# Tile 0 of x loaded from a second queue, and the scale of A computed ahead of tile 0's statistics

## Chip, cores and metric

The kernel runs on one Trainium2 chip, on 8 cores at once. The metric is the device time in microseconds (us) of the slowest core. A profile shows one execution; its engines are PE (TensorE, matmul), DVE (VectorE), ACT (ScalarE), POOL (GpSimd) and SP (SyncE, which only issues DMAs here).

## What is computed

The input x is (2, 2048, 2048), float32: two batch entries, channels, positions.

```python
x = L0_attn_x
xn = _layernorm(x, axis=-1)
s = _L0_attn_ref(xn)      # attention between the two batch entries of each position, plus xn
g = _silu(_L0_ffn_ref(xn, W_base, b_base, W_router, b_router, lora_A, lora_B))
x = x + s * g
```

`_L0_ffn_ref` is `xn @ W_base.T + b_base` plus a mixture of 8 LoRA experts of rank 16: `h = xn @ lora_A`, weights by a sparsemax of the router's logits, `h * weights @ lora_B`.

## The kernel before

Each core computes a quarter of the channels and a half of the output positions. Its own rows are 8 tiles of 128 rows by 2048 positions (tiles 0 to 7); 24 more tiles (8 to 31) are read only for sums over channels that the attention needs. A tile has two halves of 1024 positions: "own" (xo) and "rest" (xr).

For each own tile DVE or ACT computes mean and variance (`stats` on DVE: four chunks of 512 positions, then an aggregation into `mv`, line 954), POOL makes the reciprocal deviation of them (`factors`, lines 529 to 547), DVE (tile 0) or ACT (the others) normalises the tile in place, PE transposes it (`transposes`, line 1332), and ACT and DVE split the transposed tile into a high and a low float16 part (yt_hi, yt_lo). The matmuls `base` (lines 1467 to 1470) and `hidden` (lines 1352, 1354) need these parts.

A (the LoRA matrices lora_A, a_t, 1 MB in two transfers of 512 KB, 4 KB to a row) and the router (r_t, 64 KB, 512 bytes to a row) lie in the buffer g. They are split into float16 parts too, and for this they get a power of two as a scale, from the sum of their squares: PE multiplies them with themselves (`gram_aug(0)`, `gram_aug(1)`, line 1364, the last of them waits for r_t), DVE sums the two diagonals (`gram_sum_aug`, line 958), PE adds over the partitions (`total_aug`, lines 1388 and 1389, semaphore s_sum), DVE makes the scale (`scales(0, 2, ...)`, lines 978 to 989, semaphore s_scale). ACT waits for that scale with `aug_hi(0)` (lines 644 and 645), the first computing instruction on its queue.

`warm(n, ...)` (line 1444) issues n matmuls on constants whose result nobody reads; with a semaphore as its argument it first waits for it. They stand between the first steps on PE.

The order on each engine is written out by hand. SP's queue begins with A's second and first half, r_t, and the four quarters of tile 0 (`load_first(h, part)`: half h, chunk `part`, 128 rows of 2 KB, 256 KB). Each quarter has its own semaphore: s_xo[0] and s_xr[0] for chunk 0 of either half, s_x0[0] and s_x0[1] for chunk 1. Behind them come tile 1, lora_B and the weights. DVE's queue begins with `gram_sum_aug`, `stats(0, 0)` (waits for s_xo[0] and s_x0[0]), `scales(0, 2, ...)`, `stats(0, 1)` (waits for s_xr[0] and s_x0[1]), `aug_lo(0)`, `normalise(0)`. PE's queue begins:

```python
warm(30)
gram_aug(0)
gram_aug(1)
warm(10, s_xo[0], 16)
total_aug()
pe.wait_ge(s_ident, 1)
warm(12, s_xr[0], 16)
warm(10, s_mv, 1)         # then 20 more, and transposes(0, 0)
```

Of the kernel before, what the change touches and what calls it, by code (L numbers as in the profile page):

```python
# [15 lines left out]
def build(nc, x_nat, w_t, a_t, r_t, lora_b, bias_t, b_router, x_t, out_t):  # L16
# [8 lines left out]

    TILES, P, L = x_nat.shape
    OB, _, KB, _ = w_t.shape
    PAIRS = TILES // 2
    C = PAIRS * P
# [3 lines left out]
    HL = OB * P  # L33
    CH = 512
# [30 lines left out]
    with ExitStack() as ctx:  # L65
# [3 lines left out]
        def sem(name):  # L69
            return ctx.enter_context(nc.semaphore(name))  # L70
# [76 lines left out]
        s_xo = [sem(f"s_xo{k}") for k in range(XRING)]  # L147
        s_xr = [sem(f"s_xr{k}") for k in range(RESTRING)]
        s_x0 = [sem(f"s_x0_{h}") for h in range(2)]
# [52 lines left out]
        def own_cols(t):  # L202
            return xo[:, t % XRING, :]

        def rest_cols(t):
            return xr[:, t % RESTRING, :]

        def chunks(t, size):

            return [part[:, c:c + size] for part in (own_cols(t), rest_cols(t)) for c in range(0, HL, size)]  # L210
# [50 lines left out]
        def gram_bank(b=None):  # L261

            return z[1][:, 0:2 * P] if b is None else (z[2][:, 0:P], z[1][:, 2 * P:3 * P])[b]

        def sums(first, last):

            return (red if first < 2 + 3 * GRAMS else hb[:, 2 * AUG:CH])[:, first:last]
# [41 lines left out]
        def _(sp):  # L309
            def load_own(t):  # L310
                before = t - XRING
                if before >= 0:
                    wait_own_free(sp, before)
                    if before < OWN:
                        sp.wait_ge(s_tp, tp_index(before, NQ - 1) + 1)
                sp.dma_start(own_cols(t), x_nat[t][:, 0:HL]).then_inc(s_xo[t % XRING], 16)

            def load_first(h, part):

                cols = slice(part * CH, (part + 1) * CH)  # L320
                place = (own_cols(0), rest_cols(0))[h][:, cols]
                sp.dma_start(place, x_nat[0][:, h * HL:(h + 1) * HL][:, cols])\
                    .then_inc(((s_xo[0], s_xr[0])[h], s_x0[h])[part], 16)

            def load_rest(t):
                before = t - RESTRING
                if 0 <= before < OWN:
                    sp.wait_ge(s_tp, tp_index(before, NQ - 1) + 1)
                elif before >= 0:
                    wait_stats(sp, before)  # L330
                sp.dma_start(rest_cols(t), x_nat[t][:, HL:L]).then_inc(s_xr[t % RESTRING], 16)
# [8 lines left out]
            def load_a(j):  # L340
                ks = slice(j * KB // 2, (j + 1) * KB // 2)
                sp.dma_start(a_raw[:, ks, :], a_t[:, ks, :]).then_inc(s_a[j], 16)
                if j == 0:
                    sp.dma_start(r_raw, r_t).then_inc(s_r, 16)
# [29 lines left out]

            load_a(1)
            load_a(0)
            load_first(0, 0)
            load_first(1, 1)
            load_first(0, 1)
            load_first(1, 0)  # L380
            load_own(1)
            load_rest(1)
            load_b(0)
# [254 lines left out]
        def _(act):  # L638
            a = nc.scalar.activation

            def aug_hi(j):
                if j == 0:
                    act.wait_ge(s_scale, 1)
                    a(a_hl[:, :, 0, ER:AUG], r_raw, ACT.Copy, scale=scale[:, 1:2])
                a(a_hl[:, 4 * j:4 * j + 4, 0, 0:ER], a_raw[:, 4 * j:4 * j + 4, :], ACT.Copy, scale=scale[:, 0:1]).then_inc(s_ahi, 1)
# [116 lines left out]
            def exponentials():  # L762
                act.wait_ge(s_arg, 1)
                a(ex[:, :], ex[:, :], ACT.Exp).then_inc(s_exp, 1)

            aug_hi(0)
            aug_hi(1)
            aug_hi(2)
            aug_hi(3)
            row_sums(1)  # L770
# [165 lines left out]
        def _(dve):  # L936
            v = nc.vector

            def stats(t, half):

                slot = t % BNRING
                if half == 0:
                    if done := len([k for k in range(t + 1 - BNRING) if k not in ACT_STATS]):
                        dve.wait_ge(s_mv, done)
                    dve.wait_ge(s_xo[t % XRING], 16 * (t // XRING + 1))
                else:
                    dve.wait_ge(s_xr[t % RESTRING], 16 * (t // RESTRING + 1))
                for c in range(half * HL // CH, (half + 1) * HL // CH):
                    if t == 0 and c % 2:
                        dve.wait_ge(s_x0[half], 16)  # L950
                    v.bn_stats(bn[:, slot, c, :], chunks(t, CH)[c])  # L951
                if half:
                    dve.drain()
                    v.bn_aggr(mv[:, t, :], bn[:, slot, :, :]).then_inc(s_mv, 1)  # L954

            def diagonal(gram, col):

                return v.scalar_tensor_tensor(out=junk_g[:, :], in0=gram, scalar=1.0, in1=ident[:, :], op0=ALU.mult,
                                              op1=ALU.mult, accum_out=ssq[:, col:col + 1])

            def gram_sum_aug():
                dve.wait_ge(s_ident, 1)
                dve.wait_ge(s_gram, 1)
                diagonal(gram_bank()[:, 0:P], 0)
                dve.drain()
                diagonal(gram_bank()[:, P:2 * P], 2).then_inc(s_gsum, 1)
# [6 lines left out]
            def scales(e, count, unscale_exp):  # L973

                c = slice(e, e + count)
                dve.wait_ge(s_sum, e if e else 1)
                if e < 2:
                    v.tensor_scalar(tot[:, c], sums(0, 2), 2.0 ** -100, None, ALU.max)
                elif e < 2 + GRAMS:
                    v.tensor_copy(tot[:, c], sums(3 * e - 4, 3 * e - 3))  # L980
                else:
                    v.tensor_reduce(tot[:, c], sums(3 * e - 4, 3 * e - 1), AX.X, ALU.add)
                dve.drain()
                v.tensor_scalar(half_exp[:, c], tot[:, c].bitcast(U32), 0xFE * EXP, None, ALU.bitwise_and)
                dve.drain()
                for k, exponent in enumerate(unscale_exp):
                    one = slice(e + k, e + k + 1)
                    v.tensor_scalar(unscale_u[:, one], half_exp[:, one], 0.5, float(exponent * EXP), ALU.mult, ALU.add)
                v.tensor_scalar(scale_u[:, c], half_exp[:, c], -0.5, float(204 * EXP), ALU.mult, ALU.add).then_inc(s_scale, 1)  # L989
# [143 lines left out]
                v.tensor_tensor(y, y, xt_place(f)[:, cols], ALU.add).then_inc(s_ov, 1)  # L1133

            gram_sum_aug()
            stats(0, 0)
            scales(0, 2, [64, 42])
            stats(0, 1)
            aug_lo(0)
            normalise(0)  # L1140
# [178 lines left out]
        def _(pe):  # L1319
# [42 lines left out]
            def gram_of(out, block, start, stop):  # L1362
                block = high_halves(block)
                return mm(out, block, block, start=start, stop=stop)  # L1364

            def gram_aug(j):
                pe.wait_ge(s_a[j], 16)
                out = gram_bank()
                for k in range(j * KB // 2, (j + 1) * KB // 2):
                    gram_of(out[:, 0:P], a_raw[:, k, :], k == 0, k == KB - 1)  # L1370
                if j == 1:
                    pe.wait_ge(s_r, 16)
                    gram_of(out[:, P:2 * P], g[:, 4, 0:KB * E], True, True).then_inc(s_gram, 1)
# [12 lines left out]
            def total_aug():  # L1386
                pe.wait_ge(s_gsum, 1)
                mm(sums(0, 1), ones[:, :], ssq[:, 0:1], start=True, stop=True)
                mm(sums(1, 2), ones[:, :], ssq[:, 2:3], start=True, stop=True).then_inc(s_sum, 1)
# [49 lines left out]
            def warm(n, *ready):  # L1439

                if ready:
                    pe.wait_ge(*ready)
                for _ in range(n):
                    mm(z[0][:, 0:2 * P], warm_f16[:, 0:P], warm_f16[:, :], start=True, stop=True)  # L1444
# [38 lines left out]
            warm(30)  # L1483
            gram_aug(0)
            gram_aug(1)
            warm(10, s_xo[0], 16)
            total_aug()
            pe.wait_ge(s_ident, 1)
            warm(12, s_xr[0], 16)
            warm(10, s_mv, 1)  # L1490
# [189 lines left out]
```

## Time and profile before

| | us |
|---|---|
| median of 3 runs | 256.47 (256.32 to 256.92) |
| the profiled execution | 256.91 |
| its span on the slowest core | 255.1 |
| its span on the fastest core | 251.7 |

| engine | busy us (share of the span) |
|---|---|
| PE | 245.1 (96%) |
| DVE | 197.5 (77%) |
| ACT | 177.2 (69%) |
| POOL | 131.8 (52%) |

The span runs from the first to the last instruction of a core. Times in the rows are microseconds from the span's start unless marked ns. "Granted clock" is the share of PE's full clock (2.4 GHz) that the chip let it have: 1.00 or 0.50. "From issue to landing" is the time from the start of a DMA instruction to its last semaphore update.

### The profile page before, as it was taken

To read this page: it belongs to the slowest core of one execution; us is meant where nothing else is said; L and a number is where in the kernel's file an instruction comes from. 1 tells how busy PE (TensorE), PEld (TensorE's weight loads), DVE (VectorE), ACT (ScalarE), POOL (GpSimd) and SP (SyncE) were. 2 spreads that over 40 slices of the span, in tenths; PEclk is the share of its full clock that TensorE was granted. 3 is DMA by queue.
4 is the path that set the end of the run, shared out by engine and by line. 5 is a ranking of instruction groups with operands and counts; after the bars stand their busy time and mean duration, and the time that the engine had idled before them with its cause. 6 is when DMAs were issued, how large, how long until landed. Compare 5 with 4: busy or idle time off the path is not lost.

```text
span 255.1 us, 4876 instructions; the slowest of 8 cores (251.7 to 255.1 us)
## 1 busy us (share of the span) xinstructions
PE 245.1 (96%) x1702; PEld 149.9 (59%) x1702; DVE 197.5 (77%) x373; ACT 177.2 (69%) x307; POOL 131.8 (52%) x225
## 2 busy tenths in 40 slices
PE   8379999999999999999999999999999999999994
PEld 5268999999789754444344343444344444444594
DVE  0067999999999889799897992979984277996571
ACT  2039979898688789976694799938937879235521
POOL 2002334057730423628796873574774905999900
PEclk9769999999999999999999999999999999999999
DMA  6999999991799463996879979589629400029644
GB/s 139 190 334 292 307 207 260 292 319 69 191 155 407 137 148 83 259 294 229 175 268 283 315 210 316 168 212 327 202 36 293 167 3 0 3 44 348 205 146 166
DMA packets 17736, 52.30 MB, mean 205 GB/s; under 512 B 2224, under 2 KB 2864, under 8 KB 17712
## 3 DMA queue, kind: packets, MB, share of 16 engines
q1 hardware_dynamic: 17712, 51.99, 69.6%
q8 instruction: 14, 0.23, 0.4%
q14 instruction: 10, 0.08, 0.1%
HBM read 47.78 MB, written 4.19 MB: 204 GB/s over the span
## 4 chain that ended last, share of the span: by engine, by line
PE 91%; DMA 4%; DVE 1%; POOL 1%; SPq 0%; issue 0%; DVEq 0%; ACT 0%; POOLq 0%
PE z L1467 22%; PE z L1470 21%; PE z L1469 21%; PE hb L1352 6%; PE tp L1332 6%; DMA xo<-x_nat 4%; PE red L1424 3%; PE hb L1354 3%; PE z L1444 2%; PE z L1478 1%; PE z L1480 1%; PE z L1479 1%; PE z L1364 1%; PE tp L1470 0%; PE tp L1467 0%
## 5 line engine op out<-in xcount | busy, mean ns | idle before, releaser
L1470 PE MATMUL z<-yt_hi,w_lo 128*128 128x512 f16 (+2 forms) x320 | 103.7, 334 | 0.0
L1469 PE MATMUL z<-yt_lo,w_hi 128*128 128x512 f16 (+2 forms) x320 | 103.7, 334 | 0.0
L1467 PE MATMUL z<-yt_hi,w_hi 128*128 128x512 f16 (+2 forms) x320 | 102.9, 334 | 0.0
L565 POOL TENSOR_TENSOR xo<-xo 128x1024 f32<-128x1024 f32 x16 | 37.5, 2364 | 31.0 <-DVE xo L1109 19.4
L1467 PEld LDWEIGHTS z<-yt_hi,w_hi 128*128 128x128 f16 x320 | 31.1, 99 | 28.3 <-issue 3.4
L1470 PEld LDWEIGHTS z<-yt_hi,w_lo 128*128 128x128 f16 x320 | 31.3, 98 | 25.3
L1469 PEld LDWEIGHTS z<-yt_lo,w_hi 128*128 128x128 f16 x320 | 31.3, 98 | 24.2
L529 POOL TENSOR_SCALAR ve<-mv 128x2 f32<-128x2 f32 (+1 forms) x20 | 7.2, 358 | 59.2 <-DVE mv L954 49.9
L951 DVE BATCH_NORM_STATS2 bn<-xo 128x6 f32<-128x512 f32 x48 | 30.1, 674 | 3.8 <-DMA xo<-x_nat 3.8
L951 DVE BATCH_NORM_STATS2 bn<-xr 128x6 f32<-128x512 f32 x48 | 30.3, 673 | 0.0
L1107 DVE SCALAR_TENSOR_TENSOR xo<-xo,rstd 128x1024 f32<-128x1024 f32 x12 | 19.3, 1606 | 9.1 <-ACT xo L727 9.1
L1012 DVE SCALAR_TENSOR_TENSOR w_lo<-w_raw,scale,w_hi 128x1024 f16<-128x1024 f32 (+1 forms) x20 | 23.1, 1165 | 3.7 <-ACT w_hi L673 3.6
L673 ACT ACTIVATE w_hi<-w_raw,scale 128x1024 f16<-128x1024 f32 (+1 forms) x20 | 19.0, 970 | 9.2 <-DVE scale L989 9.2
L1352 PE MATMUL hb<-a_hl,yt_hi 128*128 128x272 f16 x128 | 23.2, 279 | 0.0
L727 ACT ACTIVATE xo<-xo,off,rstd 128x1024 f32<-128x1024 f32 x12 | 14.6, 1235 | 12.1 <-POOL off L551 12.1
L1354 PE MATMUL hb<-a_hl,yt_lo 128*128 128x136 f16 x128 | 22.8, 223 | 0.0
L1444 PE MATMUL z<-ones 128*128 128x256 f16 x109 | 17.4, 325 | 4.5 <-DMA xo<-x_nat 2.6
L711 ACT ACTIVATE yt_hi<-tp 128x512 f16<-128x512 f32 x32 | 17.5, 595 | 5.3 <-PE tp L1332 5.3
L1022 DVE TENSOR_TENSOR yt_lo<-tp,yt_hi 128x512 f16<-128x512 f32 x32 | 20.4, 677 | 0.4 <-issue 0.2
L579 POOL TENSOR_TENSOR xo<-xo,xr 128x512 f32<-128x512 f32 x11 | 15.1, 1399 | 9.1 <-DVE xo L1125 9.1
L743 ACT ACTIVATE g<-z,bias,unscale 128x512 f32<-128x512 f32 (+2 forms) x17 | 12.2, 738 | 9.6 <-PE z L1480 9.5
L573 POOL TENSOR_TENSOR xo<-yt_hi,yt_lo 128x512 f32<-128x512 f16 x16 | 18.4, 1188 | 0.0
(145 smaller groups left out, 406.9 us busy)
## 6 DMA issues: line engine op xcount, KB each, us to landing
xo<-x_nat SPq DMA_DIRECT2D x31, 512.0 KB, 7.5
xr<-x_nat SPq DMA_DIRECT2D x31, 512.0 KB, 8.9
w_raw<-w_t SPq DMA_DIRECT2D x16, 512.0 KB, 8.9
xr<-x_t SPq DMA_DIRECT2D x16, 256.0 KB, 6.4
out_t<-xo SPq DMA_DIRECT2D x15, 256.0 KB, 4.3
g<-a_t SPq DMA_DIRECT2D x2, 512.0 KB, 6.9
xo<-x_nat SPq DMA_DIRECT2D x2, 256.0 KB, 11.3
xr<-x_nat SPq DMA_DIRECT2D x2, 256.0 KB, 11.3
```

Of the source, the lines that this page charges most:

```text
L565: q.tensor_tensor(second, second, first, ALU.add).then_inc(s_fold, 1)
L673: a(w_hi[:, b % WRING, part], w_raw[:, b % RAWRING, part], ACT.Copy, scale=scale[:, 2 + b:3 + b])\
L951: v.bn_stats(bn[:, slot, c, :], chunks(t, CH)[c])
L1012: v.scalar_tensor_tensor(out=w_lo[:, b % WRING, part], in0=w_raw[:, b % RAWRING, part], scalar=one, in1=w_hi[:, b % WRING, part], op0=ALU. ...
L1022: v.tensor_tensor(yt_lo[part], tp[i % TPBANKS][:, :].rearrange("p (k r) -> p k r", k=4), yt_hi[part], ALU.subtract).then_inc(s_lo, 1)
L1107: v.scalar_tensor_tensor(out=x1, in0=x1, scalar=rstd[:, one], in1=x0, op0=ALU.mult, op1=ALU.subtract)
L1352: mm(hb[:, 0:2 * AUG], yt_hi[:, k, t * P:(t + 1) * P], a_hl[:, k, :, :].rearrange("p h r -> p (h r)"), start=(k == 0), stop=False)
L1354: last = mm(hb[:, 0:AUG], yt_lo[:, k, t * P:(t + 1) * P], a_hl[:, k, 0, :], start=False, stop=(k == KB - 1))
L1444: mm(z[0][:, 0:2 * P], warm_f16[:, 0:P], warm_f16[:, :], start=True, stop=True)
L1467: mm(out, w_hi[:, w, ks], yt_hi[:, k, cols], start=(k == 0 and (start == 0 or f == GROUPS - 1)), stop=False)
L1469: mm(out, w_hi[:, w, ks], yt_lo[:, k, cols], start=False, stop=False)
L1470: mm(out, w_lo[:, w, ks], yt_hi[:, k, cols], start=False, stop=False)
```

## The change

The four transfers of tile 0 are issued by ScalarE, as the first instructions of its queue, in place of SyncE, and in the order own 0, own 1, rest 0, rest 1 (before: own 0, rest 1, own 1, rest 0). What is behind them on SyncE's queue moves up. On DVE, `scales` moves ahead of `stats(0, 0)`. On PE, `total_aug` moves ahead of the ten warm matmuls that wait for the first quarter of x.

```diff
             load_a(1)
             load_a(0)
-            load_first(0, 0)
-            load_first(1, 1)
-            load_first(0, 1)
-            load_first(1, 0)
             load_own(1)
             load_rest(1)
...
         @block.scalar
...
+            def load_first(h, part):
+
+                cols = slice(part * CH, (part + 1) * CH)
+                place = (own_cols(0), rest_cols(0))[h][:, cols]
+                nc.scalar.dma_start(place, x_nat[0][:, h * HL:(h + 1) * HL][:, cols])\
+                    .then_inc(((s_xo[0], s_xr[0])[h], s_x0[h])[part], 16)
...
+            load_first(0, 0)
+            load_first(0, 1)
+            load_first(1, 0)
+            load_first(1, 1)
             aug_hi(0)
...
             gram_sum_aug()
+            scales(0, 2, [64, 42])
             stats(0, 0)
-            scales(0, 2, [64, 42])
             stats(0, 1)
...
             gram_aug(1)
+            total_aug()
             warm(10, s_xo[0], 16)
-            total_aug()
```

## Rows read from the trace of the kernel before

**Rows 1.** Spans of all cores: two cores.
```profile
core 0: 252.5 us, clock 0.993
core 1: 255.1 us, clock 0.987
```

**Rows 2.** Chain that ended last, core 1: start, us, what.
```profile
2.09 11.28 DMA xo<-x_nat
...
18.44 0.28 DVE mv L954
...
22.31 1.09 PE tp L1332 x8
```

**Rows 3.** Timeline of PE, core 0: start, us, engine, line, op, out<-in, xcount.
```profile
13.41 6.40 PE L1444 MATMUL z<-ones 128*128 128x256 f16 x42 [0.41 <-DMA xr<-x_nat]
19.65 1.04 PE L1332 MATMUL tp<-ident,xo 128*128 128x128 f32 x8
```

**Rows 4.** DMA issues of 0 to 3.28 us, core 1: count, KB each, median us to landing.
```profile
g<-a_t SPq DMA_DIRECT2D x2, 512.0 KB, 6.9
xo<-x_nat SPq DMA_DIRECT2D x1, 256.0 KB, 11.3
...
g<-r_t SPq DMA_DIRECT2D x1, 64.0 KB, 8.4
```

**Rows 5.** Timeline of SyncE, core 1.
```profile
1.62 0.42 SPq L344 DMA_DIRECT2D g<-r_t  x1
...
3.97 0.74 SPq L322 DMA_DIRECT2D xr<-x_nat  x1
4.75 2.51 SPq L316 DMA_DIRECT2D xo<-x_nat  x1
```

**Rows 6.** Timeline of PE, core 1, 9 to 22 us.
```profile
9.39 1.45 PE L1364 MATMUL z<-g 128*128 128x128 bf16 x17 [2.11 <-DMA g<-a_t]
13.41 2.31 PE L1444 MATMUL z<-ones 128*128 128x256 f16 x10 [2.58 <-DMA xo<-x_nat]
...
15.81 0.56 PE L1389 MATMUL red<-ssq,ones 128*128 128x1 f32 x2
...
18.76 3.45 PE L1444 MATMUL z<-ones 128*128 128x256 f16 x30 [0.75 <-DVE mv L954]
```

**Rows 7.** Timeline of DVE, core 1, 10 to 18 us.
```profile
10.95 0.29 DVE L958 SCALAR_TENSOR_TENSOR junk_g<-z,ident 128x128 f32<-128x128 f32 x1 [10.95 <-PE z L1364]
...
11.54 0.08 DVE L958 DVE_READ_ACCUMULATOR junk_g<-z,ident 128x1 f32 x1
...
16.41 0.16 DVE L978 TENSOR_SCALAR tot<-red 128x2 f32<-128x2 f32 x1 [1.04 <-PE red L1389]
...
17.02 0.16 DVE L989 TENSOR_SCALAR scale<-half_exp 128x2 uint32<-128x2 uint32 x1
17.09 1.28 DVE L951 BATCH_NORM_STATS2 bn<-xr 128x6 f32<-128x512 f32 x2
```

**Rows 8.** Timeline of ACT, core 1.
```profile
0.73 1.28 ACT L644 ACT_TABLE_LOAD   x1 [0.73 <-PEq L1668]
17.21 0.40 ACT L644 ACTIVATE a_hl<-g,scale 128x128 f16<-128x128 f32 x1 [15.20 <-DVE scale L989]
```

**Rows 9.** Windows of core 1: busy by engine, then PEclk, DMA share, GB/s.
```profile
2.00:4.70 2.70, 2.70 (x14) 1.95 (x13) 0.00 (x0) 0.01 (x1) 0.00 (x0) 1.00 0.83 132
4.70:7.00 2.30, 2.30 (x14) 1.65 (x12) 0.00 (x0) 0.00 (x0) 0.00 (x0) 1.00 1.06 283
7.00:10.00 3.00, 0.89 (x14) 0.62 (x12) 0.00 (x0) 0.00 (x0) 0.00 (x0) 1.00 0.90 101
10.00:13.00 3.00, 0.83 (x10) 0.56 (x7) 0.60 (x4) 0.00 (x0) 0.00 (x0) 0.51 0.92 294
13.00:16.00 3.00, 2.59 (x13) 2.03 (x14) 1.39 (x2) 0.00 (x0) 0.00 (x0) 0.50 1.03 372
```

**Rows 10.** Timeline of DVE, core 0: the aggregation of tile 0.
```profile
15.26 0.26 DVE L954 BATCH_NORM_AGGREGATE mv<-bn 128x2 f32<-128x24 f32 x1
```

More of the change, by code:

```diff
@@ L316, in load_own @@
                 sp.dma_start(own_cols(t), x_nat[t][:, 0:HL]).then_inc(s_xo[t % XRING], 16)
[L318 to L323, printed above, removed]
             def load_rest(t):
```

## The prediction

> **What bounds the kernel now.** I read the spans of the cores first. The time is that of the slowest core, core 1, with 255.1 us; core 0 has 252.5 [rows 1]. The profiled execution took 256.91 us, so 1.8 us lie outside the span; the median of the three runs is 256.47, and I apply my shift to that median.
>
> Next comes the chain that ended last, in its first 32 us [rows 2]. It goes from the issue of x's first quarter through its landing, the statistics of tile 0 (line 954 ends at 18.72), POOL's factors, DVE's normalising and the first transpose of tile 0 at 22.31. Behind that point everything is fixed work: from the first transpose to the end core 1 needs 255.1 - 22.31 = 232.8 us, core 0 252.5 - 19.65 = 232.9 [rows 1, 2, 3]. Two cores that start their transposes 2.7 us apart end 2.6 us apart. So the change is worth what it does to the first transpose of the slowest cores, and I only have to redo the first 22 us.
>
> From the statistics to that transpose it is 22.31 - 18.72 = 3.6 us (POOL's factors, then half of the normalising). I call the end of the statistics M; on core 1 M = 18.72.
>
> What sets M now are two chains that meet on DVE. One is x: its pieces are issued at 2.09 to 3.97 and take 11.3 us each to land [rows 2, 4, 5], so the first is there at 13.4 and the last at 15.3. The other is A's scale: r_t lands at 1.62 + 8.4 = 10.0 [rows 4, 5], the gram ends at 10.84 [rows 6], DVE has its two diagonals done at 11.62 [rows 7]. Then the total waits on PE behind ten warm matmuls that wait for x: they run 13.41 to 15.7, the total's last matmul ends at 16.37 [rows 6], DVE makes the scale 16.41 to 17.18, and only then come the last two chunks of statistics [rows 7]. The last chunks lie in the buffer since 15.3 and wait 1.8 us for the scale. That is the time that the change aims at.
>
> **What the change takes away.** The total no longer stands behind the ten warm matmuls (2.3 us at half clock [rows 6]), and x's four issues leave SyncE's queue, so that loads behind them are issued about 2.7 us earlier: the first of them went out at 4.75 and now can at about 2.1 [rows 5]. That alone is worth nothing, as those transfers only queue behind A. On ScalarE the four issues (some 0.4 to 0.7 us each, as SyncE's are [rows 5]) cost nothing: it is idle but for its table load until 17.21 [rows 8], some 12 us of cover.
>
> **What it adds.** All four chunks of statistics of tile 0 now stand behind the scale on DVE, two of which were done before. The chain from the landing of r_t (R) to M becomes, by the durations of core 1: to the end of the gram 0.9 (10.02 to DVE's start at 10.95); the diagonals 0.67 (to 11.62); the total 1.1, nothing in front of it, at half clock as now (its two matmuls, each in two passes, run from 15.5 to 16.37, with a weight load ahead); the scale 0.75 (16.41 to 17.18); four chunks at 0.64, 2.56; aggregation with its drain 0.35 [rows 2, 6, 7]. Sum 6.3, so M = R + 6.3. With R as it is, 10.0, M would be 16.3, which is 2.4 us earlier than 18.72. The chunks would be reached at 13.4 to 15.3, and x would be just in time for that even if it landed as late as now.
>
> But R does not stay. A and x now are in two queues that feed the same DMA engines, and these have no room: their share of busy time on core 1 is 0.83 from 2.0 to 4.7, then 1.06, 0.90, 0.92 and 1.03 up to 16 us [rows 9]. Every row of x that goes ahead of a row of A or of r_t pushes R back. The break-even is a delay of R by 2.4 us. A row of A is 4 KB and a row of an x piece 2 KB, and 128 rows of a transfer go over 16 engines, so an engine has 16 rows of A, 8 of r_t and 32 of x. If the engines take turns row by row, 24 of the 32 rows of x pass before r_t is through, three quarters. What x costs is read from the rows: r_t lands at 10.0 and the last of x at 15.3, 5.3 us for all of it [rows 4]. Three quarters are 4.0 us. The other bound: 0.75 MB at the 372 GB/s that these engines reach between 13 and 16 us [rows 9] are 2.1 us.
>
> Between them lies the question of the slow start. From 7 to 10 us the engines were busy for 0.90 of the time and moved 101 GB/s, where x's first rows pass; from 2.0 to 4.7 they moved 132, where A's first rows pass; in between 283 and later 294 to 372 [rows 9]. At 350 GB/s the 0.3 MB of 7 to 10 take 0.9 us, so about 2.1 us of x's cost are waiting, not moving. If the two slow starts lie beside each other now, some of this is hidden. No row shows two queues at once, so it may be all or nothing; I take half, 1.0 us, and a delay of R of 4.0 - 1.0 = 3.0 us. The ends are 0 (x only fills gaps) and 5.3 (all of x ahead of r_t). R = 13.0, M = 19.3: 0.6 later than now.
>
> Here the Trainium skill speaks against the change too: DMA: Bandwidth & Descriptors, Issuing engines are not separate DMA queues, has it that transfers started by several engines run on the same 16 DMA engines and interleave, and that starting them from two saves just the time of issuing. That is the full 4.0 or more of the sum above, M = 20.3 or later; the busy shares agree so far as they go [rows 9], while no row before shows a second queue.
>
> One cost more, on PE. Its granted clock stood at half (1.2 GHz) on core 1 from about 10 us, after PE had been idle from 7.3 to 9.4 and was idle again from 10.84 [rows 6, 9]; it was back at full (2.4 GHz) for the 30 warm matmuls at 18.76, 0.115 us each, when PE had worked almost without a break since 13.41. With A landing later the idle stretch grows to some 5 us in one piece, and the 22 warm matmuls that were begun at 13.4 begin at about 15.7, behind the total. At half clock (0.23 us each by the ten that took 2.31) 22 take 5.0 us and end at 20.7, where M is 19.3; the 30 behind M need 3.45 at full clock [rows 6]. Core 0 shows what comes of that: its 42 warm matmuls ran without a break for 6.40 us, part of them at the low clock, and its first transpose came 19.65 - 15.52 = 4.1 us behind M in place of 3.6 [rows 3, 10]. So this costs 0 (clock back early) to 1.4 us (20.7 + 3.45 against 19.3 + 3.6); I take 0.3. The total and the scale pass no step of SyncE's or POOL's. ScalarE gets more slack: the scale is now 2.9 us ahead of M instead of 1.5.
>
> **Sum:** 3.0 delay - 2.4 + 0.3 = +0.9 to +1.0. 256.47 + 0.95 = 257.4 us.
>
> **The rivals.**
> Slow starts overlap (faster). A's own slow first rows leave gaps, x's rows go into them, and R slips by less than 1.9 us. For it: at 2.0 to 4.7 the engines move 132 GB/s, a third of what they can, so 2.7 us x 220 GB/s = 0.6 MB of room. Against it: they count as 0.83 busy then, and I know of no row in which a waiting engine does other work. It decides at a delay of 2.4 us minus the 0.5 that can be told from noise. Middle case, delay 0.9: M = 17.2, -1.5, 255.0 us; the limit is 254.1, at no delay.
> Break-even: a delay of 1.9 to 2.9 us, 256.0 to 257.0, middle 256.5. ScalarE's table load of 1.28 us at 0.73 [rows 8] may stay ahead of its issues; then x starts at 2.0, no earlier than now, and A has some rows' start. Turns may also be longer than a row: with a whole transfer's rows of an engine to a turn, A, x, A, x, r_t, two of four pieces are ahead of r_t, half of 5.3, 2.65. The Trainium skill's same page, DMA: Bandwidth & Descriptors (Queues, rings and completion order) has the engines go round between the queues, in turns of several descriptors; by that it would be this case, +0.3.
> Full serial cost: the slow start of x hits A, the delay is 4.0 to 5.3, M = 20.3 to 21.6. That is +1.6 to +2.9, 258.1 to 259.4, middle 258.7; PE's warm matmuls are then no later than DVE. For it: the shares near 1. A special case: the change does nothing for x, as x was never what DVE waited for at the end; true in part already, and in the sum.
>
> **How the numbers follow.** About 0.5 us, 0.2%, is what a measurement of this kernel can tell from no change. My forecast (+0.5 to +1.5) has 0.33, the full serial cost 0.22, break-even 0.17, overlap 0.28. So slower 0.55, same 0.17, faster 0.28. For 8 in 10 the range takes in all but the outer tenth of the overlap and of the serial case: 254.8 to 259.2. Mine alone is 257.0 to 258.0.
>
> **What would show it.** In the changed profile: a second DMA queue; r_t's time to landing, now 8.4, near 11.4 (10 or less: overlap; 12.5 or more: serial); the gram ending near 14, no idle DVE between the scale and the fourth chunk, M at 19.3, the first transpose near 23.2 and 232.8 us behind it. PE's granted clock between 13 and 19 shows the last term. If DVE waits for x between chunks, my order of landings is wrong; if the distance behind the first transpose isn't 232.8, the claim that only the head counts is. What would make me wrong is above all two queues getting more out of the DMA engines at the start than one.

## The result and the profile after

The changed kernel takes 258.47 us (median of 5 runs, 257.74 to 258.65) where the kernel before, run beside it, takes 256.92: the ratio is 1.0061, with a 95% interval of 1.0045 to 1.0077. It is slower, by 1.6 us or 0.6%. The forecast was slower by 0.95 us.

The spans of the profiled execution, which took 258.09 us (same view as [rows 1]):

```profile
core 1: 255.7 us, clock 0.978
...
core 6: 256.3 us, clock 0.980
```

The slowest core is now core 6. The page's part on DMA queues shows that the change does what it says, with a second queue that carries tile 0's 1 MB (the issues stand beside it; the last number is the median from issue to landing, as in [rows 4]):

```profile
q1 hardware_dynamic: 17136, 50.94, 71.4%
q10 hardware_dynamic: 576, 1.05, 1.6%
```

```profile
g<-a_t SPq DMA_DIRECT2D x2, 512.0 KB, 8.3
xo<-x_nat ACTq DMA_DIRECT2D x2, 256.0 KB, 8.6
xr<-x_nat ACTq DMA_DIRECT2D x2, 256.0 KB, 12.8
...
g<-r_t SPq DMA_DIRECT2D x1, 64.0 KB, 11.2
```

r_t, issued at 1.63, lands at 12.8 in place of 10.0. It is later on every core: before, four cores (1, 2, 5, 7) had it at 9.6 to 10.0 and the other four at 7.7 to 8.4; now four have it at 12.3 to 12.8 and four at 11.4 to 11.7. The timeline of PE on core 6, which answers to [rows 6] and [rows 3]:

```profile
11.43 1.99 PE L1364 MATMUL z<-g 128*128 128x128 bf16 x17 [3.96 <-DMA g<-a_t]
14.26 0.59 PE L1388 MATMUL red<-ssq,ones 128*128 128x1 f32 x2 [0.84 <-DVE junk_g L958]
14.71 0.56 PE L1389 MATMUL red<-ssq,ones 128*128 128x1 f32 x2
15.14 8.54 PE L1444 MATMUL z<-ones 128*128 128x256 f16 x52
23.52 1.04 PE L1332 MATMUL tp<-ident,xo 128*128 128x128 f32 x8
```

And that of DVE, which answers to [rows 7]:

```profile
13.53 0.29 DVE L958 SCALAR_TENSOR_TENSOR junk_g<-z,ident 128x128 f32<-128x128 f32 x1 [13.53 <-PE z L1364]
...
15.31 0.16 DVE L978 TENSOR_SCALAR tot<-red 128x2 f32<-128x2 f32 x1 [1.11 <-PE red L1389]
...
15.99 1.28 DVE L951 BATCH_NORM_STATS2 bn<-xo 128x6 f32<-128x512 f32 x2
...
18.53 0.26 DVE L954 BATCH_NORM_AGGREGATE mv<-bn 128x2 f32<-128x24 f32 x1
...
21.53 0.81 DVE L1003 TENSOR_SCALAR xo<-xo,mv,rstd 128x1024 f32<-128x1024 f32 x1 [1.88 <-POOL rstd L531]
```

DVE goes through all four chunks without a wait, and M, the end of tile 0's statistics, is 18.79: the slowest core before had 18.72. (Over the eight cores M is 17.5 to 19.0 now and was 15.3 to 18.7; the time goes by the slowest.) Yet the first transpose starts at 23.52, not at 22.31. Its tile is normalised at 22.34; in front of it on PE stand 52 warm matmuls that ran in one piece from 15.14 for 8.54 us. The chain that ended last says the same: it no longer passes x, tile 0's statistics or POOL, but A's landing, the gram, its diagonals on DVE, the total and the warm matmuls.

```profile
1.16 10.22 DMA g<-a_t
...
15.28 8.40 PE z L1444 x52
23.68 0.87 PE tp L1332 x8
```

Why 8.54 us: the windows of core 6 (columns as in [rows 9]) have the clock at half until beyond 19 us.

```profile
10.00:13.00 3.00, 1.57 (x15) 1.58 (x16) 0.00 (x0) 0.00 (x0) 0.00 (x0) 0.58 1.01 322
13.00:16.00 3.00, 2.16 (x13) 1.64 (x12) 1.14 (x10) 0.00 (x0) 0.00 (x0) 0.50 1.00 342
16.00:19.00 3.00, 3.00 (x16) 2.13 (x15) 2.93 (x9) 2.88 (x6) 0.04 (x1) 0.50 0.99 312
19.00:22.00 3.00, 3.00 (x22) 2.37 (x21) 1.12 (x2) 2.66 (x5) 2.08 (x6) 0.72 1.01 283
```

How late the warm matmuls are differs by core: the first transpose comes 3.61 us behind M on core 0, so not late at all, and 3.83 to 4.73 us behind it on the others. Behind the first transpose nothing has moved: 256.3 - 23.52 = 232.8 us, as before, and 232.7 to 232.9 on all eight cores.

### The profile page after: what moved, and what is told of

The parts are those of the page before. It is cut to its first block, busy times and chain, and to the rows that moved or that the text cites. A ratio compares the mean times of both kernels' runs of the same rounds, so it can differ in the third digit from the quotient of the medians.

```text
span 256.3 us, 4876 instructions; the slowest of 8 cores (254.2 to 256.3 us)
## 1 busy us (share of the span) xinstructions
PE 247.0 (96%) x1702; PEld 151.5 (59%) x1702; DVE 196.7 (77%) x373; ACT 177.4 (69%) x307; POOL 131.5 (51%) x225
## 4 chain that ended last, share of the span: by engine, by line
PE 94%; DMA 4%; DVE 0%; issue 0%; ACT 0%; SPq 0%; DVEq 0%
PE z L1467 22%; PE z L1469 21%; PE z L1470 21%; PE hb L1352 6%; PE tp L1332 5%; PE z L1444 4%; DMA g<-a_t 4%; PE red L1424 3%; PE hb L1354 3%; PE z L1364 2%; PE z L1478 1%; PE z L1480 1%; PE z L1479 1%; PE tp L1469 0%; PE tp L1467 0%; PE tp L1470 0%
## 5 line engine op out<-in xcount | busy, mean ns | idle before, releaser
L554 POOL TENSOR_TENSOR xo<-xo 128x1024 f32<-128x1024 f32 x16 | 37.4, 2362 | 31.1 <-DVE xo L1109 20.1
L1107 DVE SCALAR_TENSOR_TENSOR xo<-xo,rstd 128x1024 f32<-128x1024 f32 x12 | 18.6, 1550 | 9.0 <-ACT xo L723 9.0
L723 ACT ACTIVATE xo<-xo,off,rstd 128x1024 f32<-128x1024 f32 x12 | 14.6, 1234 | 11.8 <-POOL off L540 11.8
L707 ACT ACTIVATE yt_hi<-tp 128x512 f16<-128x512 f32 x32 | 17.5, 594 | 7.5 <-PE tp L1332 7.5
L1444 PE MATMUL z<-ones 128*128 128x256 f16 x109 | 18.6, 345 | 1.2 <-POOL ones L504 1.2
## 6 DMA issues: line engine op xcount, KB each, us to landing
xr<-x_nat ACTq DMA_DIRECT2D x2, 256.0 KB, 12.8
```

Of the source, the lines that this page charges most:

```text
L554: q.tensor_tensor(second, second, first, ALU.add).then_inc(s_fold, 1)
L1107: v.scalar_tensor_tensor(out=x1, in0=x1, scalar=rstd[:, one], in1=x0, op0=ALU.mult, op1=ALU.subtract)
```

## The experiments

Eleven kernels, in three groups: the first four below, the next four, the last three. Each is compared with the kernel before on the same chip, whose median was 256.93, 257.20 and 257.38 us in the three groups, so that kernels of different groups are compared by their ratios; these stand with their 95% interval. R is r_t's landing, M the end of tile 0's statistics, T the first transpose. The questions were: which half of the change costs, whether PE's warm matmuls are what is late, and what sharing the DMA engines costs by itself.

### The order alone

Against the kernel before; the loads stay on SyncE.

```diff
             gram_sum_aug()
+            scales(0, 2, [64, 42])
             stats(0, 0)
-            scales(0, 2, [64, 42])
...
+            total_aug()
             warm(10, s_xo[0], 16)
-            total_aug()
```

> All loads stay on SyncE's queue; only A's total and scale move ahead of tile 0's statistics on DVE and of the ten warm matmuls on PE. My theory (A's landing is what the second queue costs, and PE's warm matmuls at the low clock what it costs beside): r_t lands at 10.0 as before, the end of tile 0's statistics M falls from 18.7 to about 16.4 (x's last piece at 15.3 then sets it), PE's 52 warm matmuls run from 13.4 and end at 20.7, so the first transpose comes at about 20.8 in place of 22.3: 1.4 us faster than the kernel before. Rival (the reordering itself is at fault, as all four chunks now stand behind the scale): M and the time no better than before, or slower by up to 1.5 us.

Measured: 256.11 us, ratio 0.9970 (0.9961 to 0.9979), 0.8 us faster, where 1.4 was expected. Core 0, one of the two slowest:

```profile
12.94 8.54 PE L1444 MATMUL z<-ones 128*128 128x256 f16 x52 [0.17 <-DMA xo<-x_nat]
21.31 1.04 PE L1332 MATMUL tp<-ident,xo 128*128 128x128 f32 x8
```

```profile
16.21 0.26 DVE L954 BATCH_NORM_AGGREGATE mv<-bn 128x2 f32<-128x24 f32 x1
```

M is 16.5, as computed, 2.2 us better than before; T is 21.3, because the same 52 warm matmuls take the same 8.54 us. So the new order is a gain, the rival falls, and PE eats more of it than the 0.8 us that I had allowed (T would be 20.1 at M + 3.6). On the other slowest core, core 5, T is even 6.0 us behind M, as the last 42 of its warm matmuls wait for x until 13.61 and end at 21.2. This kernel, and the same with one gap of PE filled (below), are the only ones whose interval lies wholly ahead of the kernel before.

### The queue alone

Against the changed kernel; tile 0 stays on ScalarE's queue, the two orders are those of before (the diff above, reversed).

> Tile 0's four transfers go to ScalarE's queue, the orders on DVE and PE stay those of the kernel before. My theory: r_t lands at 12 to 12.9 as in the changed kernel, the total waits behind ten warm matmuls, M is 19.1 on the slowest core, but these ten keep PE busy, so the granted clock is back earlier and PE isn't late: first transpose at M + 3.6 = 22.7, time +0.3 to +0.5 us against before. Rival (the queue is harmless, the order costs): time as before. Rival (the queue alone costs more than the whole change): over +1.5.

Measured: 257.30 us, ratio 1.0019 (1.0008 to 1.0030), +0.5 us by the ratio. Core 7, one of the two slowest:

```profile
11.67 2.00 PE L1364 MATMUL z<-g 128*128 128x128 bf16 x17 [4.50 <-DMA g<-a_t]
13.46 2.34 PE L1444 MATMUL z<-ones 128*128 128x256 f16 x10
...
18.84 3.45 PE L1444 MATMUL z<-ones 128*128 128x256 f16 x30 [0.89 <-DVE mv L954]
22.39 1.09 PE L1332 MATMUL tp<-ident,xo 128*128 128x128 f32 x8
```

A is as late as in the changed kernel, but x's first quarter is there already, so the ten warm matmuls follow the gram without a gap. PE works on from 11.67, the clock is full when M comes, and PE waits 0.89 us for M in place of being late. The expectation held, though M and T came 0.3 us earlier than I had them (18.8 and 22.4). Together with the order alone it shows that the two halves don't add: -0.8 and +0.5 make +1.6. The second queue (with the new order of the quarters) costs 0.5 us with the old order on DVE and PE, and 2.3 with the new one. My reading is that with A late the new order takes away the work that kept PE going while DVE read the diagonals; no run fills that gap of 0.84 us alone.

### PE's idle stretch filled

Against the changed kernel:

```diff
-            warm(30)
+            warm(66)
             gram_aug(0)
```

> The changed kernel with 36 more warm matmuls at PE's start (66 in place of 30), which fill PE's idle stretch of 7.4 to 11.4 us. If the low clock of PE is what the change costs: the gram, the total and the 52 warm matmuls run at the full clock, M = r_t's landing (12.9) + 5.4 = 18.3, first transpose 21.9, 1.6 us faster than the changed kernel and 0.3 faster than before. Rival (the late landing of A itself costs): M + 3.6 moves by no more than 0.2, time 257.5 or more where the changed kernel has 258.1.

Measured: 256.68 us, ratio 0.9996 (0.9983 to 1.0009): level with before, and 1.7 us faster than the changed kernel, for 36 more useless matmuls. Core 6:

```profile
11.61 1.15 PE L1364 MATMUL z<-g 128*128 128x128 bf16 x17 [1.03 <-DMA g<-a_t]
...
14.09 2.56 PE L1444 MATMUL z<-ones 128*128 128x256 f16 x22
17.80 3.45 PE L1444 MATMUL z<-ones 128*128 128x256 f16 x30 [1.15 <-DVE mv L954]
21.34 1.09 PE L1332 MATMUL tp<-ident,xo 128*128 128x128 f32 x8
```

A lands no earlier than in the changed kernel, and still T is 21.34, 2.2 us earlier: 1.1 from the warm matmuls (T - M is 3.61 again) and 1.1 at M, of which 0.7 come from the gram and the total at full clock and 0.4 from r_t, which landed at 12.4 in this execution. Full clock on PE thus gives back all that the change loses. That doesn't make the sharing of the DMA engines free: r_t is as late as before this edit, and what that costs is asked further down. T is a full microsecond better than before's 22.31, but the time isn't: on this core PE stands still for 1.18 us at 36.9, where the chain names no releaser ("issue"), and 234.2 us follow T in place of 232.8. Core 2 has the same stop; on the other six cores 232.8 or 232.9 us follow T. (This profiled execution took 257.34 us, 0.7 above the median, so the stop need not be in all of them.)

```profile
38.08 0.22 PE L1470 MATMUL z<-yt_hi,w_lo 128*128 128x128 f16 x1 [1.18 <-issue]
```

### Fewer warm matmuls

Against the changed kernel:

```diff
-            warm(10, s_mv, 1)
-            warm(8)
-            warm(4)
-            warm(4)
-            warm(4)
+            warm(8, s_mv, 1)
```

> The changed kernel with 22 of the 52 warm matmuls between the total and the first transpose taken out (8 of the 30 behind M stay). If PE's own queue of warm matmuls is what is late (52 at mostly 0.21 us from 15.1 to 23.5 where DVE's normalised tile is ready at 22.4): they end at 21.5, the first transpose starts at M + 3.6 = 22.4, 1.1 us faster than the changed kernel, level with before. Rival (DVE and x are what is late): no change against the changed kernel. If the clock stays low behind it, the gain is smaller by what the transposes and the first hidden matmuls lose.

Measured: 258.54 us, ratio 1.0064 (1.0044 to 1.0085), no better than the changed kernel. Core 4, one of the two slowest of the profiled execution with 255.6 us:

```profile
15.11 5.76 PE L1444 MATMUL z<-ones 128*128 128x256 f16 x30
22.38 1.09 PE L1332 MATMUL tp<-ident,xo 128*128 128x128 f32 x8 [1.51 <-DVE xo L1003]
```

PE's matmuls are no longer late: PE waits 1.51 us for the normalised tile, and T is M + 3.6 on all cores. So the step was as expected, and the time, expected level with before, wasn't. This profiled execution took 257.45 us, the least of the six. The other five took 258.3 to 259.5, and in two of them the mean granted clock of the slowest core was 0.973 and 0.974, where no core of the changed kernel had less than 0.978. That fits the last sentence of the expectation, that the low clock then lasts into the real work; but those executions have no trace, so where it fell isn't shown. What is shown is that leaving 22 warm matmuls out gains nothing, although they were late.

### The order with PE's first gap filled, and the gap filled alone

The order alone with `warm(48)` in place of `warm(30)` at the start; and the kernel before with that one edit.

> All loads on SyncE's queue; total and scale moved ahead as in the change; 18 more warm matmuls at PE's start (48 in place of 30), which fill its idle stretch up to 9.3 us. My theory (without the bridge the same kernel was 0.8 us faster than before, and PE was late by 0.6 to 2.4 us behind its low clock on the slow cores): PE at full clock, M about 16.4, first transpose at M + 3.6 = 20.0, 2.0 to 2.4 us faster than before, and 2 us faster than the changed kernel with a bridge: that difference is the price of the second queue. Rival (the low clock isn't what made PE late there): no faster than 256.1, 0.8 us ahead of before.

> The kernel before with 48 warm matmuls at PE's start in place of 30, nothing else. It tells how much of the bridge's gain is the bridge's alone. With the full clock the ten warm matmuls ahead of the total take 1.1 us in place of 2.3 and the total 0.6 in place of 0.9: M falls by 1.5 from 18.7 to 17.2 on the slowest core, the time by 1.2 to 1.5 us. Rival (the order does all): within 0.3 us of before.

Measured: 256.40 us, ratio 0.9972 (0.9959 to 0.9985), the same as the order alone, and 257.13 us, ratio 1.0003 (0.9989 to 1.0016). Both expectations of a gain from filling missed. The first on its slowest core, core 3:

```profile
11.68 0.43 PE L1389 MATMUL red<-ssq,ones 128*128 128x1 f32 x2
12.96 8.62 PE L1444 MATMUL z<-ones 128*128 128x256 f16 x52 [0.85 <-DMA xo<-x_nat]
```

The gram runs at full clock, but behind the total PE stands idle for x again, and then the 52 warm matmuls take 8.62 us. The filling hasn't removed the stretch of low clock, it has moved it. The same in the other kernel, whose core 0 waits 2.94 us for x behind its gram and runs its ten warm matmuls in 2.31 us, as before. The fill in the changed kernel worked, as I read it, because x was there when the total was done: there, no wait for x stands between the total and the warm matmuls.

### What sharing costs: half the queue, and x behind r_t

Against the changed kernel, with `warm(58)` at the start: own 0 and own 1 are issued by ScalarE, rest 0 and rest 1 by SyncE behind r_t.

> The changed kernel with a bridge (58 warm matmuls at the start) in which only the first half of tile 0's transfers (own 0 and own 1) goes to ScalarE's queue, the two of the other half stay on SyncE's behind A and r_t. If the engines take turns row by row, 16 of x's rows pass an engine before r_t is through in place of 24: r_t lands about 2 us later than with one queue (on the slowest cores 12.0 in place of 10.0 and 12.9), and the time lies between that of the order with a bridge and that of the changed kernel with a bridge, about 1 us from either. Rival (a second queue as such makes the start slow, whatever is in it): the time of the changed kernel with a bridge.

Measured: 257.86 us, ratio 1.0024 (1.0008 to 1.0040). Core 4:

```profile
g<-a_t SPq DMA_DIRECT2D x2, 512.0 KB, 8.7
xo<-x_nat ACTq DMA_DIRECT2D x2, 256.0 KB, 9.2
xr<-x_nat SPq DMA_DIRECT2D x1, 256.0 KB, 10.9
g<-r_t SPq DMA_DIRECT2D x1, 64.0 KB, 10.8
```

r_t lands at 1.6 + 10.8 = 12.4 here, and at 11.3 to 12.8 over the cores: no better than with all of x on the second queue (11.4 to 12.8), where I had expected 12.0 on the slowest. Two quarters of x beside A thus cost as much as four. A slow start that is in the first rows, which were kept, would explain it; no run separates that. The time isn't between the two but above them: on core 4 PE's clock fell again (52 warm matmuls in 8.46 us), so this time says nothing on sharing.

Against the changed kernel, with `warm(48)`:

```diff
+            act.wait_ge(s_r, 16)
             load_first(0, 0)
```

> The changed kernel with a bridge (48 warm matmuls) in which ScalarE waits for r_t's landing before it issues tile 0's transfers. The second queue is in use, but not beside A. If sharing is what delays A: r_t lands at 7.7 to 10.0 as with one queue. Loads of tile 1 from SyncE's queue are then ahead of x or beside it, so x lands later than 15.3, at 17 to 19, and sets M; the time is as that of the changed kernel with a bridge or up to 2 us worse. Rival (the second queue as such): r_t at 12 or later.

Measured: 268.69 us, ratio 1.0445 (1.0422 to 1.0467). Core 3:

```profile
g<-a_t SPq DMA_DIRECT2D x2, 512.0 KB, 5.5
...
g<-r_t SPq DMA_DIRECT2D x1, 64.0 KB, 6.6
```

```profile
xo<-x_nat ACTq DMA_DIRECT2D x2, 256.0 KB, 11.9
xr<-x_nat ACTq DMA_DIRECT2D x2, 256.0 KB, 16.4
```

r_t is back at 8.2, and at 8.2 to 10.0 over the cores: it is the sharing that delays A, not the second queue as such. Nor is it the loads that moved up on SyncE's queue, as they are just as early here. The price of x was misjudged: SyncE had by then queued 1 MB of tile 1 and more, and x took 12 to 16 us from issue to landing (the medians of its two halves). DVE read its last chunk at 27.9, where I had expected x by 19.

### Every gap of PE filled, on one queue and on two

On the order alone, with `warm(48)` at the start:

```diff
+            warm(6)
             total_aug()
-            warm(10, s_xo[0], 16)
+            warm(36)
             pe.wait_ge(s_ident, 1)
-            warm(12, s_xr[0], 16)
             warm(10, s_mv, 1)
```

> Loads on SyncE's queue, total and scale moved ahead, and warm matmuls without a wait in every gap of PE: 48 at the start, 6 between the gram and the total, 36 behind it in place of the 22 that wait for x; 30 behind M as before. The order with a bridge alone lost its gain because PE stood idle from 12.2 until x's first quarter landed at 13.7, so the low clock only came later. My theory: no low clock here, the 36 end by 16.1, M stays at 16.5 to 17.3 (x sets it), first transpose at M + 3.6 = 20.1 to 20.9, 1.4 to 2.0 us faster than before. Rival (something behind the first transpose becomes late, or the clock falls all the same): 0.8 us faster, as without the filling.

The same with the quarters of tile 0 issued in the order own 0, own 1, rest 0, rest 1:

> The one before, with tile 0's quarters issued in the order in which DVE reads them (own 0, own 1, rest 0, rest 1). x's last quarter sets M when the last quarter is not the last one read: chunk 2 then comes at 15.0 and chunk 3 behind it. In order, M falls by one chunk, 0.64 us, to 15.9 to 16.6: 2.0 to 2.6 us faster than before. Rival (x doesn't set M): as the one before.

And the changed kernel with that filling, `warm(62)` at the start:

> The changed kernel (x on ScalarE's queue) with the same filling of PE (62 warm matmuls at the start, since A lands later; then 6, 36 and 30). PE has the full clock and no wait for x, so what is left against the filled order on one queue is the price of sharing alone. r_t at 12.9 + 5.3 gives M = 18.1, first transpose 21.7: 0.4 to 0.6 us faster than before, 1.5 to 2 us slower than the filled kernel on one queue in order. Rival (sharing costs nothing once PE is no longer late): level with the filled order on one queue.

Measured: 256.83 us, ratio 0.9993 (0.9967 to 1.0019); 257.03 us, 0.9998 (0.9976 to 1.0020); 257.50 us, 1.0016 (0.9991 to 1.0040). None of the three is told from the kernel before: the times, expected 1.4 to 2.0, 2.0 to 2.6 and 0.4 to 0.6 us faster, missed, though the head does nearly what was expected. One queue, core 2:

```profile
16.78 3.44 PE L1444 MATMUL z<-ones 128*128 128x256 f16 x30 [0.47 <-DVE mv L954]
20.24 1.09 PE L1332 MATMUL tp<-ident,xo 128*128 128x128 f32 x8
```

Two queues, core 7:

```profile
14.61 7.37 PE L1444 MATMUL z<-ones 128*128 128x256 f16 x66
21.88 1.09 PE L1332 MATMUL tp<-ident,xo 128*128 128x128 f32 x8
```

The clock is full, T - M is 3.6 everywhere, and T is at most 20.5 us over the cores with one queue (20.3 in order) and 21.9 with two: 1.4 to 1.6 us is the price of sharing at T once PE's clock is out of it. In the times it doesn't stand clear of the noise, as the intervals of the three overlap.

But 20.5 is 1.8 us ahead of before and the time isn't. In part the profile misleads: on one queue the profiled execution was the fastest of twelve, 255.95 us, and what the median execution does in its further 0.9 us is in no trace. In part more than 232.8 us follow T: 234.0 on core 2. In the in-order kernel T is 19.68 on core 4, and then:

```profile
23.85 0.63 PE L1364 MATMUL z<-w_raw 128*128 128x128 bf16 x8 [1.20 <-DMA w_raw<-w_t]
```

PE waits 1.20 us for the first block of weights and 0.5 us for DVE's low part, and 256.4 - 19.7 = 236.7 us follow T. On this core the chain from 19 us on begins with a load of x issued at 11.34 that took 15.11 us. With two queues the slowest core is core 3, where T is 20.65 and 235.7 us follow; of the excess, one wait is 2.72 us, for weights that DVE splits behind the statistics of a tile whose load was issued at 122 us:

```profile
141.44 0.38 PE L1467 MATMUL z<-yt_hi,w_hi 128*128 128x512 f16 x1 [2.72 <-DVE w_lo L1012]
```

So what follows T is not a constant of the kernel. Nor is an early T enough to stretch it: the fastest core of the kernel before has a span of 251.7 us and its first transpose at 18.87, so 232.8 follow there too:

```profile
18.87 1.09 PE L1332 MATMUL tp<-ident,xo 128*128 128x128 f32 x8
```

The filled kernels bring T forward without bringing the loads forward, and late loads are what these waits lead back to; whether that is all isn't shown. Stops of PE that name no releaser come on top, as in the filled kernel above. Why these fall in the filled kernels and hardly in the others is open.

## Why the prediction was right, and where it was off

**What bounds the kernel**: right for this change. T decides, 232.8 us follow it in both kernels. The filled kernels, in which up to 236.7 us follow, show that "everything is fixed work" was too much to say; a slower kernel didn't put it to the test.

**R's delay by sharing**: forecast 3.0 us and R = 13.0; on the slowest core R is 12.8, a delay of 2.8. Row turns: from 3 to 12 us on core 6, the DMA view counts almost as many packets of one queue as of the other.

```profile
q1 hardware_dynamic: 457, 1.26, 61.3%
q10 hardware_dynamic: 447, 0.82, 38.1%
```

The two queues thus get equal shares by number of rows, as the row turns of the sum have it. Turns of a whole transfer's rows, which I had under break-even, would give x two rows for one of A's, so they aren't what these queues do. The Trainium skill, DMA: Bandwidth & Descriptors (Queues, rings and completion order), has turns of several descriptors; that the trace can't decide, as it doesn't name the engine of a row. The sentence of the same page of the Trainium skill, section Issuing engines are not separate DMA queues, that transfers of several engines interleave on the same 16 DMA engines, agrees with the trace: A's R goes from 10.0 to 12.8 when x moves beside it and back to 8.2 to 10 when x is held back. The full 4.0 us or more that I had drawn from it didn't come.

Some overlap of the slow starts there is: from 2 to 10 us the eight cores together loaded 13.2 MB in place of 11.8, and on the four slowest of them 1.42 to 1.49 MB each in place of 1.29 to 1.32. The half queue shows that the mean by which I got to 3.0, three quarters of x's 5.3 us less a guess, was right in sum and not in its parts: two quarters beside A cost as much as four. That 3.0 came so near 2.8 is in part luck.

**The chain from R to M**: forecast 6.3, measured 18.79 - 12.8 = 6.0. M was forecast 0.6 later than before and came 0.1 later (0.3 on the core where it is latest).

**PE's warm matmuls at the low clock**: the step that failed in size. The prediction had the mechanism (22 warm matmuls end behind M at half clock, 0 to 1.4 us) and took 0.3. T - M is 4.73 in place of 3.61 on core 6, 1.1 us, and 3.61 to 4.65 on the other cores: 0 to 1.1 us, inside the range given. The clock wasn't back at M on core 6, as it was in the kernel before, where the warm matmuls had run since 13.41: they begin 1.7 us later now, behind a gap of 0.84 us and the total. Filling the idle stretch ahead of the gram gives the whole loss back, 1.7 us, as the gram and the total gain too.

**Sum**: +0.6 and +0.3 forecast; +0.1 and +1.1 at T on the profiled execution, whose 258.09 us are 1.2 above before's 256.91; 1.6 between the medians. The total came near because two errors stood against each other, 0.5 too much for M and 0.8 too little for PE. The mechanism was the one that was forecast, the shares were not.

**Rivals.** The overlap (faster) fell with R = 12.8. Break-even, by its own terms, is what happened at M: a delay of 2.8 us, M 0.1 later. What made the kernel slower came on top of it, on PE. The full serial cost has the measured time in its range, but not for its reason: it wanted R at 14.0 or later.

**What was said of x**: right that x isn't what DVE waits for. x's first quarter lands at about 7.5 in place of 13.4, and nobody reads it before 15.99. And ScalarE's table load didn't hold x up, as I had thought possible: it stands behind the four issues, at 3.64.

## What to carry to other kernels

Ahead of moving a transfer to a second queue, ask which of the transfers beside it is needed first; if the engines are busy already, a second queue makes little room (12% more bytes here from 2 to 10 us), and it decides who is late. When the work in front of a stretch of filler matmuls moves, recompute at which clock the filler will run and whether it is still done in time: it stands in PE's queue like any other work. And a stretch of work that was measured as constant behind a point was measured in those kernels only; when the head has been shortened, look again for what is late next.

## What the runs showed of the hardware

Two full queues got equal shares by number of packets (457 to 447 in 9 us), though one has mostly rows of 4 KB and the other of 2 KB: the first moved 1.26 MB, the second 0.82. Four transfers of 256 KB that ScalarE issued beside a full queue of SyncE's took 12 to 16 us from issue to landing (the medians of the two halves), and 8.6 and 12.8 in the changed kernel. Filling one idle stretch of PE can move the low clock to a later one: with the gap before the gram filled, the half clock came behind the total, and 52 matmuls took 8.62 us all the same. PE stood still for 1.18 us in the middle of `base` with no releaser in the trace, and for 0.66 us at 79.1 in the kernel with fewer warm matmuls; no run told why.
